# Attention layer on 8 cores: the own group's statistics, dots and scores in another order, cut in parts of two, two and four tiles

## The diff under test

The own tiles measured by ScalarE are now 0, 4 and 5 (before 0 and 1), and VectorE measures 1, 2, 3, 6 and 7. VectorE takes the s1 dots of tiles 0 to 3 before it measures tiles 6 and 7; the norm steps and the reciprocal root of all eight tiles follow. VectorE itself centres own tiles 6 and 7, and the first four tiles of group 1 that GpSimd centred before. The own scores come in parts of tiles 0-1, 2-3 and 4-7 (before 0-3 and 4-7). The first four node tiles (before two) go through TensorE in two phases, high first. The fillers go from 15, 26, 5 to 13, 22, 6, and the second adjacency load is issued before the first half of group 1. Core of the diff:

```diff
+TWO_PHASE = 4
-BY_ACT = (2,) + (4,) * (GROUPS - 1)
+BY_ACT = (3,) + (4,) * (GROUPS - 1)
+OWN_BY_ACT = (0, 4, 5)
+OWN_NORM_STEPS = 4
+CENTRED_BY_ACT = 6
-WARM_FIRST, WARM_SECOND, WARM_THIRD = 15, 26, 5
+WARM_FIRST, WARM_SECOND, WARM_THIRD = 13, 22, 6
...
-        PARTS = ((0, 4), (4, 8), (8, 12), (12, 16)) + tuple(...)
+        OWN_PARTS = ((0, 2), (2, 4), (4, 8))
+        PARTS = OWN_PARTS + ((8, 12), (12, 16)) + tuple(...)
...
-        VALUES_FIRST = ((0,), (1, 2), (3,), (4,), (5,), (6,), (7,), ())
+        VALUES_FIRST = tuple((k,) for k in range(GROUP))
...
-        OWN_DOTTED_BEFORE, OWN_DOTTED_AT = (4, 5), (6, 7)
-        SCORED_AT, PACK_AT, NORM_FIRST_AT, SCORED_FIRST_AT = 1, 3, 5, 6
+        OWN_DOTTED_AT = (4, 5, 6, 7)
+        SCORED_AT, PACK_AT, NORM_FIRST_AT, DOTTED_LAST_AT, SCORED_FIRST_AT = 2, 3, 6, 6, 7
...
@@ sync @@
             load_first_adj(1)
+            load_adj(1)
             load_second(0)
-            load_adj(1)
...
@@ gpsimd @@
-            root(0, GROUP, NORM_STEPS)
-            pool.wait_ge(r_word_ready, 2)
-            for k in range(GROUP // 2):
-                centre_second(k)
+            root(0, GROUP, OWN_NORM_STEPS)
...
@@ scalar @@
-            for k in range(BY_ACT[0]):
-                mean_by_act(0, k)
-            for k in range(BY_ACT[0]):
-                squares_by_act(0, k)
-            for k in range(GROUP):
+            mean_by_act(0, 0)
+            squares_by_act(0, 0)
+            for k in range(4):
                 centre(0, k)
+            mean_by_act(0, 1)
+            mean_by_act(0, 2)
+            squares_by_act(0, 1)
+            squares_by_act(0, 2)
             keep_wa()
-            make_mask(0)
+            for k in range(4, CENTRED_BY_ACT):
+                centre(0, k)
             act.wait_ge(const_ready, 6)
             act.wait_ge(s1_ready, 1)
             nc.scalar.activation(r_own[:, :], ...)
-            make_mask(1)
+            make_mask(0)
             exps(0)
             keep_r(0)
             value_high(0, 0)
             keep_r(1)
+            make_mask(1)
+            exps(1)
             value_high(0, 1)
...
@@ vector @@
+            def centre_by_dve(n, k, done):
+                j = n * GROUP + k
+                nc.vector.tensor_scalar(centred[:, n, k, :], x_tile(j), neg_mean[:, j:j + 1], 0.0, ALU.add, ALU.max) \
+                    .then_inc(done, 1)
...
+            measure(0, 1)
+            means(1, 2, 0, 1)
+            measure(0, 2)
+            measure(0, 3)
+            means(2, 4, 1, 3)
+            for k in range(4):
+                dot_s1(k)
+            measure(0, 6)
+            measure(0, 7)
+            means(6, 8, 2, 5)
+            own_norm_steps()
+            dve.wait_ge(mean_ready, FIRST_STEPS)
+            for k in range(CENTRED_BY_ACT, GROUP):
+                centre_by_dve(0, k, last_centred)
+            for k in (6, 7, 4, 5):
                 dot_s1(k)
             dve.wait_ge(s1_dotted, GROUP)
...
-            for k in range(1, PARTS[0][1]):
-                dot_s2(0, k)
+            dot_s2(0, 1)
             finish_s2(0)
-            for i in OWN_DOTTED_BEFORE:
-                dot_s2(0, i)
+            dot_s2(0, 2)
+            dot_s2(0, 3)
+            finish_s2(1)
             pack(0)
...
@@ vector, group 0 @@
+                        if k == DOTTED_LAST_AT:
+                            for i in DOTTED_LAST:
+                                centre_by_dve(1, i, second_centred)
                             for i in DOTTED_LAST:
                                 dot_s2(1, i)
...
@@ tensor @@
-                if j == 1:
-                    pe.wait_ge(high_ready, 2)
+                if 1 <= j < TWO_PHASE:
+                    pe.wait_ge(high_ready, j + 1)
                     for t in range(OWN):
                         add(j, t, ("high",))
                 pe.wait_ge(value_ready, j + 1)
                 for t in range(OWN):
-                    last = add(j, t, ("rest",) if j <= 1 else ("high", "rest"))
+                    last = add(j, t, ("rest",) if j < TWO_PHASE else ("high", "rest"))
```

More of the change, by code:

```diff
@@ L213, in build_program @@
         x_second = [sem(f"x_second{i}") for i in range(2)]
+        last_centred = sem("last_centred")
         second_centred = sem("second_centred")
@@ L317, in act_measured, with act_tile, centred_by_act @@
             return sum(BY_ACT[:n])
-        PARTS = ((0, 4), (4, 8), (8, 12), (12, 16)) + tuple((n * GROUP, (n + 1) * GROUP) for n in range(2, GROUPS))
+        def act_tile(n, i):
+            return OWN_BY_ACT[i] if n == 0 else i
+        def centred_by_act(end):
+            return end - (GROUP - CENTRED_BY_ACT) - GROUP // 2
+        OWN_PARTS = ((0, 2), (2, 4), (4, 8))
+        PARTS = OWN_PARTS + ((8, 12), (12, 16)) + tuple((n * GROUP, (n + 1) * GROUP) for n in range(2, GROUPS))
+        SECOND = len(OWN_PARTS)
         PART_STARTS = {first: p for p, (first, _) in enumerate(PARTS)}
@@ L326, in last_part, with roots_before @@
         def last_part(n):
-            return n + 2
-        def chain_before(n):
-            return 2 * NORM_STEPS + 4 * PACK_STEPS + (n - 2) * (NORM_STEPS + PACK_STEPS)
+            return n + SECOND
+        def roots_before(p):
+            return 1 if p < SECOND else p - SECOND + 2
         def chain_normed(p):
-            norms = (2, 2, 3, 4)[p] if p < 4 else (p - 1) * NORM_STEPS
+            if p < SECOND + 2:
+                norms = OWN_NORM_STEPS + max(p - SECOND + 1, 0)
+            else:
+                norms = OWN_NORM_STEPS + NORM_STEPS * (p - SECOND)
             return p * PACK_STEPS + norms
-        FIRST_STEPS = (GROUP - BY_ACT[0]) // 2
-        VALUES_FIRST = ((0,), (1, 2), (3,), (4,), (5,), (6,), (7,), ())
+        FIRST_STEPS = 3
+        VALUES_FIRST = tuple((k,) for k in range(GROUP))
         VALUES_IN = ((0, 1), (2,), (3,), (4,), (5,), (6,), (7,), ())
@@ L346, in build_program @@
         HIGHS_FIRST = ((), (4, 5), (6,), (7,), (), (), (), ())
+        ACT_MEANS_FIRST = ((), (2, 3), (), (), (), (), (), ())
         ACT_SQUARES_FIRST = ((), (0, 1), (2, 3), (), (), (), (), ())
@@ L374, in load_x @@
                 if n - X_RING >= 1:
-                    sync.wait_ge(centred_ready, (n - X_RING + 1) * GROUP - GROUP // 2)
+                    sync.wait_ge(centred_ready, centred_by_act((n - X_RING + 1) * GROUP))
                 sync.dma_start(x_ring[:, (n - 1) % X_RING, :, :], x_dram[n - 1]).then_inc(x_loaded[(n - 1) % X_RING], 16)
@@ L443, in _ @@
                                pattern=[[-1, PART]], channel_multiplier=1).then_inc(const_ready, 1)
[L444 to L448, removed]
             def root(first, end, step):
@@ L453, in root @@
                     .then_inc(rstd_ready, 1)
-            root(0, GROUP, NORM_STEPS)
-            pool.wait_ge(r_word_ready, 2)
-            for k in range(GROUP // 2):
-                centre_second(k)
[L459 to L462, removed]
+            root(0, GROUP, OWN_NORM_STEPS)
+            for p in range(SECOND, len(PARTS)):
+                root(*PARTS[p], chain_normed(p))
         @block.scalar
@@ L476, in make_mask, with mean_by_act @@
                                      scale=EDGE).then_inc(mask_ready, 1)
-            def mean_by_act(n, k):
+            def mean_by_act(n, i):
+                k = act_tile(n, i)
                 if n == 0:
@@ L485, in mean_by_act @@
                     act.wait_ge(x_loaded[(n - 1) % X_RING], 16 * (n // X_RING))
-                j, count = n * GROUP + k, act_measured(n) + k
+                j, count = n * GROUP + k, act_measured(n) + i
                 if count >= ACT_OUTS:
@@ L490, in mean_by_act, with squares_by_act @@
                                      accum_out=neg_mean[:, j:j + 1]).then_inc(act_mean_ready, 1)
-            def squares_by_act(n, k):
-                j, count = n * GROUP + k, act_measured(n) + k
+            def squares_by_act(n, i):
+                j, count = n * GROUP + act_tile(n, i), act_measured(n) + i
                 act.wait_ge(act_mean_ready, count + 1)
@@ L498, in centre @@
             def centre(n, k):
-                if k < BY_ACT[n]:
+                if n == 0:
+                    if k in OWN_BY_ACT:
+                        act.wait_ge(act_mean_ready, OWN_BY_ACT.index(k) + 1)
+                    else:
+                        act.wait_ge(mean_ready, k // 2 + 1)
+                elif k < BY_ACT[n]:
                     act.wait_ge(act_mean_ready, act_measured(n) + k + 1)
-                elif n == 0:
-                    act.wait_ge(mean_ready, (k - BY_ACT[0]) // 2 + 1)
                 elif k == BY_ACT[n]:
@@ L523, in value_high @@
                     act.wait_ge(scale_ready, PART_STARTS[j] + 1)
+                if n == 0 and k >= CENTRED_BY_ACT:
+                    act.wait_ge(last_centred, k - CENTRED_BY_ACT + 1)
                 if n >= VALUE_RING:
@@ L556, in _ @@
             keep_r(1)
+            make_mask(1)
+            exps(1)
             value_high(0, 1)
+            make_mask(2)
```

(68 more changed lines are left out.)

## The program it belongs to

```python
h = maximum(layernorm(x), 0)               # x: 8192 x 256
hW = h @ W                                 # W: 256 x 256
s1, s2 = hW @ attn[:256], hW @ attn[256:]
e = leaky_relu(s1[:, None] + s2[None, :], 0.2)
e = where(adj > 0, e, -9e15)               # adj: 8192 x 8192 int32
out = x + elu(softmax(e, axis=1) @ hW)
```

## The kernel as it stood

| what | value |
|---|---|
| median time | 201.96 us |
| span of the profiled execution, slowest core | 199.2 us (cores 198.3 to 199.2) |
| TensorE busy | 193.1 us, 97% of the span, 1,710 matmuls |
| VectorE busy | 166.5 us, 84% |
| ScalarE busy | 159.5 us, 80% |
| GpSimd busy | 23.7 us, 12% |
| share of TensorE in the chain that ended last | 85% |
| share of VectorE in that chain | 7% |
| mean granted TensorE clock, die 0 and die 1 | 0.999 and 0.997 |
| all waits of TensorE on VectorE's words | 1.0 us in two waits, the longer 0.8 us |

### Profiler output for the unedited kernel

One profiled execution on the slowest core, in us unless ns is written; L12 is line 12 of the kernel. 1 busy time (PEld: TensorE's weight loads), 2 busy tenths in 40 slices (PEclk: granted clock), 3 DMA queues, 4 the chain that ended last, 5 costly groups with the idle time before them and its releaser, 6 DMA issues.

```text
span 199.2 us, 4693 instructions; the slowest of 8 cores (198.3 to 199.2 us)
## 1 busy us (share of the span) xinstructions
PE 193.1 (97%) x1710; PEld 171.9 (86%) x1710; DVE 166.5 (84%) x488; ACT 159.5 (80%) x366; POOL 23.7 (12%) x23
## 2 busy tenths in 40 slices
PE   8998999999999999999999999999999999999991
PEld 8997888888888888888888888888888888888871
DVE  0599989999999999999999999999999966015564
ACT  2788789898999999999999999999999800036653
POOL 1031922030300200030003000300210000000000
PEclk9999999999999999999999999999999999999998
DMA  5999999999999988986997689777550000000112
GB/s 123 213 355 328 401 298 327 314 337 329 306 280 296 336 283 270 294 303 235 308 314 263 253 290 313 266 271 247 211 211 5 0 0 3 0 0 30 53 53 79
DMA packets 7941, 43.80 MB, mean 220 GB/s; under 512 B 880, under 2 KB 1904, under 8 KB 3184
## 3 DMA queue, kind: packets, MB, share of 16 engines
q1 hardware_dynamic: 7776, 43.26, 66.3%
q10 hardware_dynamic: 144, 0.26, 0.5%
HBM read 42.47 MB, written 1.05 MB: 218 GB/s over the span
## 4 chain that ended last, share of the span: by engine, by line
PE 85%; DVE 7%; DMA 3%; issue 1%; ACT 1%; SPq 1%; DVEq 0%; ACTq 0%
PE acc L1069 28%; PE acc L1073 27%; PE acc L1071 27%; DMA x_own<-x_own_pairs 3%; DVE dot_out L718 3%; DVE arena L778 1%; PE acc L1102 1%; DVE arena L766 1%; DVE out_rows_sb L921 1%; SPq L388 1%; PE acc L1111 1%; PE acc L1114 1%; PE acc L1118 1%; DVE stats L678 0%; DVE x_plus L915 0%
## 5 line engine op out<-in xcount | busy, mean ns | idle before, releaser
L1069 PE MATMUL acc<-arena 128*128 128x257 f16 x512 | 139.1, 273 | 1.0 <-DVE arena L778 1.0
L1073 PE MATMUL acc<-arena 128*128 128x257 f16 x512 | 139.0, 273 | 0.0
L1071 PE MATMUL acc<-arena 128*128 128x257 f16 x512 | 137.5, 273 | 0.0
L778 DVE SCALAR_TENSOR_TENSOR arena<-r_bc,u_word,arena 128x1024 f32<-128x1024 f32 (+1 forms) x65 | 82.1, 1263 | 3.2 <-PE acc L1073 2.9
L475 ACT ACTIVATE arena<-arena 128x1024 bf16<-128x1024 int32 x64 | 66.4, 1042 | 0.0
L1069 PEld LDWEIGHTS acc<-arena 128*128 128x128 f16 x512 | 50.1, 98 | 7.9 <-DVE arena L778 1.8
L1073 PEld LDWEIGHTS acc<-arena 128*128 128x128 f16 x512 | 50.1, 98 | 6.2
L1071 PEld LDWEIGHTS acc<-arena 128*128 128x128 f16 x512 | 50.1, 98 | 6.2
L526 ACT ACTIVATE arena<-arena,value_scale 128x256 f16<-128x256 f32 x64 | 30.0, 495 | 2.9 <-DVE value_scale L747 2.8
L766 DVE SCALAR_TENSOR_TENSOR arena<-arena,value_scale 128x256 f16<-128x256 f32 x64 | 30.1, 481 | 0.7 <-ACT arena L526 0.7
L452 POOL TENSOR_TENSOR rstd<-var_eps,neg_half 128x8 f32<-128x8 f32 (+1 forms) x9 | 15.6, 1738 | 113.8 <-DVE var_eps L707 109.9
(11 more groups left out here) (73 smaller groups left out, 103.0 us busy)
## 6 DMA issues: line engine op xcount, KB each, us to landing
arena<-adj_columns SPq DMA_DIRECT2D x31, 1024.0 KB, 7.8
arena<-x_nodes SPq DMA_DIRECT2D x6, 1024.0 KB, 10.3
x_own<-x_own_pairs SPq DMA_DIRECT2D x4, 256.0 KB, 5.9
arena<-adj_columns SPq DMA_DIRECT2D x2, 512.0 KB, 9.3
arena<-x_nodes SPq DMA_DIRECT2D x2, 512.0 KB, 12.9
out_rows<-out_rows_sb SPq DMA_DIRECT2D x8, 128.0 KB, 1.7
score_sb<-w_columns_attn ACTq DMA_DIRECT2D x1, 258.0 KB, 5.6
w_sb<-w_rows SPq DMA_DIRECT2D x1, 256.0 KB, 8.0
```

Of the source, the lines that this page charges most:

```text
L778: nc.vector.scalar_tensor_tensor(out=word[:, j % WORD_RING, rows], in0=r_bc[:, rows], scalar=u_word[:, j:j + 1], in1=mask[:, j % MASK_RING ...
L1069: nc.tensor.matmul(sums, high, value_high, start=(j == 0), stop=False)
L1071: last = nc.tensor.matmul(sums, high, value_rest, start=False, stop=False)
L1073: last = nc.tensor.matmul(sums, rest, value_high, start=False, stop=(j == TILES - 1))
```

## On the chip

About level: a run takes 0.45% more time than it did.

The changed kernel takes 202.71 us (median of 16 runs, 202.10 to 204.71) beside 201.88 us for the kernel before (16 runs). The ratio is 1.0045 with a 95% interval of 1.0028 to 1.0062: 0.8 us slower. On a second chip the same pair stood at 201.90 and 201.47 us, a ratio of 1.0019 (1.0003 to 1.0035). It is slower on both; the ratio on the second is smaller, but the two intervals overlap. The chips have a slower state, in which single executions took some 225 us; the ratios leave those out.

A forecast was written before the change was run, and what follows sets the result against it. The prediction took the first weight matmul, plus later waits, to bound the kernel: about 0.8 us earlier, the 0.16 us wait gone, up to 0.3 us lost near tile 6; net about 0.7 us less, 201.25 us, range 200.5 to 202.1.

The forecast's parts named there:

- What sets the end: TensorE from the first weight matmul at 17.82 us: runs to the end with one more wait, 0.16 us at 23.43.
- The second half of the prologue: From s1 scores to the first word: fewer dots before it, word near 16.2 us, first matmul about 0.8 us earlier.
- The s1 scores stay within 0.2 us: First half of the prologue: early dots offset ScalarE's later squares and root, so s1 scores stay near 13.34 us.
- Tiles 1 to 5 on time: TensorE after the first matmul, a tile each 2.65 us: tiles 1 to 5 arrive on time, the 0.16 us wait gone.
- up to 0.3 us lost near tile 6: Near tile 6, where the last centrings and dots precede the value on VectorE: up to 0.3 us lost.
- the 1.2 us that the prediction put on it: VectorE between words: dots 4 to 7 and group 1's first-half centrings, some 1.2 us more work, in part paid back.
- The other side that was named: Rival: s1 scores near 14.0 us, VectorE behind as much again at tiles 4 to 6, 202.4 us; chance of slower 0.10.

## Review

### Why the prediction was wrong

The prediction was a gain of 0.7 us, and the kernel lost 0.8 us. The main cause that it is slower than before is a place in ScalarE's queue. The change takes the exps of tiles 8 to 11 behind the mask of tile 10 instead of ahead of it, and their score on VectorE behind word 7. VectorE then idles before it packs these tiles, 0.44 us at least and 2.39 us where that mask waits for its adjacency load; the mask held the exps for 0.33 and for 2.28 us of that. Word 8 is late, word 15 is late, and from word 15 on TensorE runs without a wait to the end. With only this score and these exps moved back, the changed kernel took 201.39 us instead of 201.90, level with the kernel before (201.47). With only these moved as the change moves them, the kernel before took 201.79 us instead of 201.47.

That explains why it is slower, and not why the 0.75 us won at the start are gone. These went to the work that the change gives VectorE between word 0 and word 8: its busy time there rose from 17.16 to 18.59 us on the core without a late load. This is read from the timelines; no run took that work away from VectorE without adding a wait elsewhere.

- **What sets the end.** The prediction said that the first weight matmul sets it, because TensorE ran from there with one wait of 0.16 us. This is the step that failed. A small wait does not mean a large margin: before, TensorE waited 0.1 to 0.2 us for word 15 on seven cores and 0.59 us on one, so VectorE had no lead there. These waits do not stand in the list of idle times that the prediction read; they show only in the distance between two matmul starts (0.30 us instead of 0.11 on the slowest core). So everything won at the start would have had to be won at word 15 as well, 40 us later. It was not: from word 0 to word 15 VectorE took 39.5 us before and 41.1 after (means of eight cores).
- **The second half of the prologue gains 0.75 us.** Right: from the s1 scores to word 0 it was 3.69 us before and 2.94 after. The first matmul came 0.8 us after the word, except on two cores at the lower clock.
- **The s1 scores stay within 0.2 us.** Nearly so in the mean (+0.27 us), not where it counts. Before, they followed the last pair of statistics by 4.35 us. After, on seven of eight cores they followed the start of tile 2's statistics by 6.35 us, whenever the last tiles arrived, because ScalarE's squares of tiles 4 and 5 stand behind the centrings of tiles 0 to 3 and VectorE's norm steps wait for them. The latest core went from 13.46 to 14.26 us. With the own statistics put back alone, the latest core stood at 13.61, and the kernel was still 0.2% slower than before (1.0022). What this step is worth in time was not measured beside the changed kernel.
- **Tiles 1 to 5 on time, up to 0.3 us lost near tile 6.** Tiles 1 to 5 were on time in the profiled execution. At tile 6 two cores waited, 0.4 and 1.2 us, both behind a mask whose adjacency load was late. But the sum stopped at tile 6; the waits at tiles 9, 13 and 15 were left out. The price of the work that the change puts between words 0 and 8 was seen and then taken to fit into slack that did not exist: two more dots, a third pack and four centrings are 0.7, 0.4 and 1.05 us of VectorE's time. In return VectorE is no longer stretched beside GpSimd, and its busy time between the two words rose by 1.43 us, a little above the 1.2 us that the prediction put on it. With the exps back ahead of the mask and no late load, word 0 to word 15 still took 39.9 us against 39.2 before, which is most of the 0.75 us won at the start.
- **The other side that was named.** Late s1 scores and VectorE behind at tiles 4 to 6 were to end at 202.4 us. The side was right, and the late scores came, 14.26 us on the latest core. But VectorE did not fall behind by its work at tiles 4 to 6: what made the kernel slower than before was an idle VectorE, waiting for ScalarE ahead of word 8. Giving the centrings of group 1 back to GpSimd made that idle time 1.25 us instead of 0.44, and the kernel stood at 1.0043 of before.
- **The fillers.** Not in the sum. TensorE idled about 2 us before the spread, and on two cores its granted clock fell to 0.5, that is 1.2 of 2.4 GHz. With the fillers of before the clock stayed at full rate, and the kernel stood at 1.0019 of before. The first matmul came 1.1 to 1.3 us late on the two cores, and nearly all of that was hidden behind word 15; in another execution of the changed kernel 0.26 us was not, on its slowest core.

What stays open: where the rest of the 0.51 us comes from that the changed kernel won with its exps moved back, as the profiles show 0.27 us of it at word 15; and whether the change really costs more on the first chip (0.45%) than on the second (0.19%), as the two intervals overlap. Masks waited for loads on six of eight cores in the first profile; how often loads come late on each chip was not separated from the rest. The runs that put back the fillers, the own statistics, the centrings or the order of masks and loads were not timed beside the changed kernel on their chip, so how much each of them is worth is not settled.

### What to carry to other kernels

When TensorE shows hardly any waits, look at the distances between its matmul starts for the last tile at which it still waits for its feeder, and count what a change does up to that tile, not up to the first matmul. Work with a ready input that another engine needs soon goes ahead of long work in an in-order queue, and never behind an instruction that may wait for a load. Relieving one engine was worth nothing here, as it already idled for a second: read what ended its idle time first.

### What the runs showed of the hardware

- TensorE's granted clock fell to 0.5 after idle times of 1.96, 2.02, 2.08 and 2.13 us that followed matmuls without a gap, on four cores in three runs; after 1.85 us, and in another run after 2.23 us, it stayed at 1.00. The Trainium skill, "TensorE: Matmul & The Clock Gate", section "Part 1: The HAM clock gate", describes the two levels, 1.2 and 2.4 GHz; the rows at 0.50 and 1.00 agree.
- Centring a 128x256 float32 tile took VectorE 0.26 us (two in 0.52 us, start to start) and GpSimd 1.8 to 2.0 us (7.0 to 8.1 us for four, on the eight cores before).
- In one execution, tiles 0 and 1 of x reached the eight cores between 4.1 and 6.7 us, and the s1 scores spread over 2.2 us. A prologue has to be judged on the core whose data come last.
